# A dynamic 3x3 convolution on 8 cores: shorter normalising chain, features and shift in one projection, image 0's weights by tap column, and a new order of the engines

## The chip, the cores and the metric

One Trainium2 chip, 8 cores, all running the same program on 4 images each (32 images in all). There is no traffic between cores. The metric is the device time of the slowest core in microseconds; the median of three runs of the kernel before is 106.62 us (106.57 to 106.88).

## The reference, cut to what matters

```python
# x: (32, 256, 48, 48) fp32;  Cm = 64 middle channels, k = 3
xn  = groupnorm(x, G=32, eps=1e-5)                        # 8 channels a group
f   = relu(Wc @ xn + bc)                                  # (N, 64, 48, 48)
gk1 = relu(mean(xn, hw) @ Wc.T + bc)                      # (N, 64)
g   = gk1[:, :, None] * Wkk + bkk                         # (N, 64, 3, 3)
xm  = xn.reshape(N, C, 3, 16, 3, 16).max((3, 5))          # block maxima
sk  = relu(Wc @ xm + bc)                                  # (N, 64, 3, 3)
dynW = relu(Wck @ stack(g, sk) + bck)                     # (N, 64, 64, 3, 3)
y   = conv3x3(f, dynW)  (each image has its own weights) + b_ad
out = x + Wf @ y + bf                                     # (N, 256, 48, 48)
```

## The kernel before, in words

**Layout.** A core keeps its 4 images in SBUF (`X`): 128 partitions, two halves t of the channels, 2304 pixels. The 64 middle channels are held twice, in the lower 64 lanes for the even image rows and in the upper 64 for the odd ones. An image is cut in 3 chunks of 8 row pairs (c = 0, 1, 2; 384 columns of a PSUM bank). f is split in two fp16 parts, `f_hi` and `f_lo`, and so are the dynamic weights, `dyn_hi` and `dyn_lo`.

**What happens to an image n, in this order.** (1) Statistics. The mean and variance of half 0 come from two ScalarE passes (`own_mean` L448, `own_variance` L457), of half 1 either too or, for the images in `STRIPPED`, from six VectorE strips (`strip_stats` L659, L663). TensorE sums over the 8 channels of a group (`group_means` L883); ScalarE squares the deviations (`spread_square` L468 to L473); TensorE sums again (`group_squares` L894, L896); ScalarE adds the two halves and takes the root (`deviation` L479, L482); VectorE makes the reciprocal, corrects it by one Newton step and scales Wc by it (`normalise` L702 to L708), which gives `wcn_t`. (2) Block maxima: `outer_maxima` (L675) and `middle_maxima` (L681), for both halves, on VectorE; they don't need the statistics. (3) TensorE: `project` (L936), three chunks, gives f in PSUM; `project_shift` (L924) gives the bias and the gain; `project_features` (L911) the 9 pooled taps laid out in 12 slots. (4) ScalarE: `bias` (L494, L497), `f_high` (L513, for image 0 in chunks L505), `f_full` (L522). VectorE or POOL: `f_low` (L405), `pooled_features` (L714), `gain_part` (L721), `weight_sums` (L731, L734; on POOL L396, L399), `weights_high` (L686), `weights_low` (L693). (5) TensorE: `conv_first(n, c, kind)` (L954) is 3 matmuls of 128x128 weights; kind 0 is hi x hi, kind 1 needs `dyn_lo`, kind 2 needs `f_lo`. `conv_second(n, c)` (L966) is 12 matmuls of 64 columns for the neighbouring rows, which read copies of f shifted between the lane halves by DMA (`stack_high`, `stack_low`, issued by SP). (6) `y_out` (ScalarE L539 or VectorE L746) copies y to SBUF; `unit(n, c, t)` is two TensorE matmuls with Wf (L982) and two VectorE additions into `X` (L757); for the two units in `BY_ACT` ScalarE and POOL do it. (7) SP stores.

**What sets the order.** Nothing is planned while the kernel runs: every engine runs a list written out by hand (L991 to L1090 on TensorE, and the like elsewhere), each item behind its semaphore waits, so an engine that waits for one item does nothing of what stands behind it. SP's list holds all DMAs, loads included. Units use two pairs of PSUM banks in turn: `IN_F_PAIR` says which are in the banks that `project` uses too; a bank is taken again only when it was read (`take`). All small products share one bank, with a wait for the last reader (`small_bank_read`). `keep_warm(k)` (L850) is k matmuls of zeros whose result nobody reads, k from `WARM`. `output_weights` on POOL (L386) waits for `bias_products` (L857) on TensorE, and POOL's `f_low(0)` stands behind it.

## Time and profile before

| | before |
|---|---|
| median of 3 runs | 106.62 us |
| the profiled execution's own time | 107.13 us |
| its span on the slowest core (core 4) | 105.3 us |
| spans of the 8 cores | 103.7 to 105.3 us |
| TensorE busy | 93.1 us (88%) |
| VectorE busy | 79.2 us (75%) |
| ScalarE busy | 51.5 us (49%) |
| POOL busy | 30.4 us (29%) |
| bytes moved by DMA | 22.12 MB, mean 210 GB/s |
| mean granted TensorE clock of the 8 cores | 0.988 to 1.000 |

The span is what the trace covers on that core; 1.8 us of the execution's time lie outside it. Busy shares are means over stages: TensorE's 93.1 us hold 15.3 us of matmuls of zeros (L850), which do nothing for the result. To see what bounds the kernel the time has to be read stage by stage, and for TensorE by what it waited for in its written order.

### The profile page before, as it was taken

The numbers are of one execution on the slowest core, as the hardware profiler recorded it, in microseconds if no ns is written. First come the engines' busy times: TensorE is split into PE (matmuls) and PEld (weight loads), VectorE is DVE, ScalarE is ACT, GpSimd is POOL, SyncE is SP. The second block draws the span as 40 slices with busy tenths as digits, with TensorE's granted clock in tenths as the row PEclk, the third lists the DMA queues.
The fourth block names the chain that finished last, engine by engine and source line by source line (L and its number), as shares of the span: only waits on it lengthen the run. The fifth ranks groups of instructions, "written<-read, shape, count | busy, mean of one in ns | idle before, by whom it ended". The sixth has DMA issues, their size and how long they took to land.

```text
span 105.3 us, 1795 instructions; the slowest of 8 cores (103.7 to 105.3 us)
## 1 busy us (share of the span) xinstructions
PE 93.1 (88%) x664; PEld 46.1 (44%) x664; DVE 79.2 (75%) x132; ACT 51.5 (49%) x93; POOL 30.4 (29%) x30
## 2 busy tenths in 40 slices
PE   0399999996988999999999999999999699999830
PEld 0344545483544556434265444754245343534310
DVE  0377687969995999999914999958499786645680
ACT  5004934899997987689478942400066000010100
POOL 7304970049270005406057800000007900000000
PEclk9999999999999999999999999999999999999998
DMA  3969999999259935058973551633666058773765
GB/s 53 198 210 266 316 363 322 329 339 329 114 138 185 322 74 130 21 126 217 398 300 123 131 131 71 234 149 149 269 251 208 0 125 307 296 304 149 299 239 209
DMA packets 6183, 22.12 MB, mean 210 GB/s; under 512 B 672, under 2 KB 928, under 8 KB 5280
## 3 DMA queue, kind: packets, MB, share of 16 engines
q1 hardware_dynamic: 6176, 22.02, 65.2%
q8 instruction: 5, 0.08, 0.3%
q14 instruction: 2, 0.02, 0.0%
HBM read 9.81 MB, written 9.44 MB: 183 GB/s over the span
## 4 chain that ended last, share of the span: by engine, by line
PE 56%; DMA 21%; ACT 10%; SPq 3%; issue 2%; POOL 2%; DVE 2%; DVEq 1%; ACTq 0%
PE ps L982 19%; PE ps L954 15%; DMA X<-x 15%; PE ps L966 12%; PE ps L936 8%; DMA odd_stack<-f_lo 7%; ACT unused L448 4%; POOL f_lo L405 2%; ACT unused L457 2%; DVE X L757 2%; PE ps L911 2%; ACT f_hi L505 1%; ACT f L522 1%; SPq L321 1%; SPq L322 1%
## 5 line engine op out<-in xcount | busy, mean ns | idle before, releaser
L757 DVE SCALAR_TENSOR_TENSOR X<-ps,out_bias,X 128x384 f32<-128x384 f32 x44 | 24.6, 610 | 8.8 <-PE ps L982 8.8
L982 PE MATMUL ps<-Y,const 64*128 64x384 f32 x96 | 21.3, 528 | 2.0 <-issue 0.9
L936 PE MATMUL ps<-X,wcn_t 128*64 128x384 f32 x96 | 17.9, 494 | 0.2 <-DVE wcn_t L708 0.2
L448 ACT ACTIVATE unused<-X 128x2304 bf16<-128x2304 f32 x6 | 12.7, 2118 | 9.3 <-DMA X<-x 9.2
L850 PE MATMUL ps<-f_hi 128*32 128x448 f16 x68 | 15.3, 384 | 0.0
L539 ACT ACTIVATE Y<-ps 128x384 f32<-128x384 f32 x8 | 3.8, 490 | 21.3 <-PE ps L966 21.3
L675 DVE TENSOR_REDUCE feats<-X 128x6 f32<-128x1536 f32 x8 | 13.8, 1740 | 0.4 <-DMA X<-x 0.4
L405 POOL TENSOR_TENSOR f_lo<-f,f_hi 128x1152 f16<-128x1152 f32 x4 | 10.1, 2518 | 12.2 <-ACT f L522 12.2
L457 ACT ACTIVATE unused<-X,shift 128x2304 bf16<-128x2304 f32 x6 | 13.3, 2211 | 0.0
L982 PEld LDWEIGHTS ps<-Y,const 64*128 64x128 f32 x96 | 7.7, 185 | 10.8 <-issue 10.1
L421 POOL TENSOR_TENSOR X<-X,held 128x768 f32<-128x768 f32 x2 | 3.6, 1816 | 24.2 <-ACT held L552 24.2
L936 PEld LDWEIGHTS ps<-X,wcn_t 128*64 128x64 f32 x96 | 7.3, 136 | 6.8 <-issue 5.3
L850 PEld LDWEIGHTS ps<-f_hi 128*32 128x32 f16 x68 | 6.8, 104 | 6.9 <-issue 2.0
L966 PE MATMUL ps<-even_stack,dyn_hi 128*64 128x384 f16 x36 | 8.0, 332 | 0.2 <-DMA odd_stack<-f_lo 0.2
L513 ACT ACTIVATE f_hi<-ps,f_bias 128x1152 f16<-128x1152 f32 x3 | 3.7, 1226 | 9.2 <-PE ps L936 9.2
L966 PE MATMUL ps<-odd_stack,dyn_hi 128*64 128x384 f16 x36 | 8.0, 332 | 0.0
L966 PE MATMUL ps<-even_stack,dyn_lo 128*64 128x384 f16 x36 | 7.9, 328 | 0.0
L966 PE MATMUL ps<-odd_stack,dyn_lo 128*64 128x384 f16 x36 | 7.9, 328 | 0.0
L954 PE MATMUL ps<-f_hi,dyn_hi 128*128 128x384 f16 x36 | 7.5, 330 | 0.0
L954 PE MATMUL ps<-f_hi,dyn_lo 128*128 128x384 f16 x36 | 7.3, 330 | 0.0
L954 PE MATMUL ps<-f_lo,dyn_hi 128*128 128x384 f16 x36 | 7.3, 329 | 0.0
L681 DVE TENSOR_REDUCE feats<-X 128x3 f32<-128x768 f32 x8 | 7.3, 944 | 0.0
(93 smaller groups left out, 119.4 us busy)
## 6 DMA issues: line engine op xcount, KB each, us to landing
X<-x SPq DMA_DIRECT2D x7, 1152.0 KB, 15.3
out<-X SPq DMA_DIRECT2D x9, 768.0 KB, 4.3
out<-X SPq DMA_DIRECT2D x6, 384.0 KB, 2.4
X<-x SPq DMA_DIRECT2D x2, 576.0 KB, 11.2
even_stack<-f_hi SPq DMA_DIRECT2D x4, 169.0 KB, 2.6
odd_stack<-f_hi SPq DMA_DIRECT2D x4, 169.0 KB, 2.7
even_stack<-f_lo SPq DMA_DIRECT2D x4, 169.0 KB, 2.6
odd_stack<-f_lo SPq DMA_DIRECT2D x4, 169.0 KB, 3.6
```

The costliest lines, as they stand in the source:

```text
L405: nc.gpsimd.tensor_tensor(f_lo[inner], f32[:, n % 2], f_hi[inner], ALU.subtract) \
L448: nc.scalar.activation(unused[:], X[:, n, t, :], ACT.Identity, scale=1.0 / PIX, accum_out=feats[:, n, t, MEAN:MEAN + 1]).then_inc(act_mean, 1)
L457: nc.scalar.activation(unused[:], X[:, n, t, :], ACT.Square, scale=1.0 / SIDE, bias=shift[:, n, t:t + 1], accum_out=feats[:, n, t, VAR:VAR ...
L539: nc.scalar.activation(Y[:, n, CPIX * c:CPIX * (c + 1)], ps[:, conv_bank(n, c), 0:CPIX], ACT.Identity).then_inc(y_ready[n][c], 1)
L675: nc.vector.tensor_reduce(found[:, 0:K:K - 1], blocks[:, 0:K:K - 1], AX.XY, ALU.max).then_inc(maxima[n], 1)
L681: nc.vector.tensor_reduce(found[:, 1], blocks[:, 1], AX.XY, ALU.max).then_inc(maxima[n], 1)
L757: ins = nc.vector.scalar_tensor_tensor(out=rows, in0=ps[:, bank + q, 0:CPIX].rearrange("p (r w) -> p r w", w=SIDE), scalar=out_bias[:, t:t ...
L850: nc.tensor.matmul(ps[0:CM // 2, 1, 0:BANK - CM], zeros, f_hi[:, LAST, 0:1, 0:CM // 2].to_broadcast([P, (BANK - CM) // (CM // 2), CM // 2] ...
L936: mm = nc.tensor.matmul(ps[CM * h:CM * (h + 1), F_BANK + c, 0:CPIX], wcn_t[:, n, t, :], rows_of(n, t, c)[:, h], start=(t == 0), stop=(t == ...
L954: nc.tensor.matmul(ps[:, conv_bank(n, c), 0:CPIX], w[:, n, kx, 0:2, :].rearrange("p s o -> p (s o)"), f[:, n, r:r + CROWS, kx:kx + SIDE], ...
L966: mm = nc.tensor.matmul(ps[rows, conv_bank(n, c), 0:CPIX], w[:, n, kx, slot, :], f[:, n, r + CROWS * c:r + CROWS * (c + 1), kx:kx + SIDE], ...
L982: nc.tensor.matmul(ps[:, bank + q, 0:CPIX], wft[lanes, t, :], Y[lanes, n, CPIX * c:CPIX * (c + 1)], start=True, stop=True).then_inc(out_mm, 1)
```

## The change

* `spread_square` writes the negative group mean to both halves with one ScalarE instruction instead of three (one with an accumulator, one copy); `deviation` is one instead of two (root of variance + eps straight from PSUM). For that `group_means` and `group_squares` sum the two halves on TensorE: 4 instead of 2 and 8 instead of 4 matmuls in the code. `normalise` reads the variance from PSUM and has five VectorE instructions instead of four.
* Features and shift: 9 taps + 2 columns, each projected once per lane half. `project_both` for images 1 to 3; `project_shift` and `project_features` one behind the other for image 0. The slots are laid out afterwards by `pooled_features`, now 3 VectorE instructions instead of 1.
* Image 0's dynamic weights are made column by column (kx = 0, 1, 2) on VectorE, and its `conv_first` of kinds 0 and 1 is written as single `conv_tap`s.
* Half 1 of image 0 is loaded in 3 pieces instead of 2.
* `STRIPPED` is (0, 1) instead of (0, 2); `BY_ACT` is empty; `WARM` (46, 3, 7, 3) instead of (46, 4, 10, 8).
* All lists (SP, POOL, ScalarE, VectorE, TensorE) are in a new order.

```diff
-WARM = (46, 4, 10, 8)
+PIECES = 3
+WARM = (46, 3, 7, 3)
-        STRIPPED = (0, 2)
+        STRIPPED = (0, 1)
-        BY_ACT = [(0, 0, 0), (1, 2, 0)]
-        SUMS_ON_POOL = [0, 2]
-        SUMS_ON_DVE = [1, 3]
+        BY_ACT = []
+        SUMS_ON_POOL = [1, 2]
+        SUMS_ON_DVE = [3]
...
@@ SP @@
             stack_high(0)
+            stack_low(0)
             load(3, 0)
-            stack_low(0)
+            load(3, 1)
             stack_high(1)
             stack_low(1)
-            load(3, 1)
...
@@ POOL @@
             kernel_weights()
             output_weights()
-            weight_sums(0)
             f_low(0)
+            weight_sums(1)
             f_low(1)
-            add_held(0, 0, 0)
             weight_sums(2)
-            f_low(2)
-            add_held(1, 2, 0)
             f_low(3)
...
@@ spread_square, deviation @@
-                nc.scalar.activation(shares[:, 0:HALVES], stats(n)[:, 0], ACT.Identity, scale=-1.0,
-                                     accum_out=feats[:, n, 0, NEG:NEG + 1]).then_inc(neg_ready, 1)
-                act.wait_ge(neg_ready, 2 * n + 1)
+                nc.scalar.activation(feats[:, n, :, NEG], group_mean(n).to_broadcast([P, HALVES]), ACT.Identity,
+                                     scale=-1.0).then_inc(neg_ready, 1)
+                act.wait_ge(neg_ready, n + 1)
...
-                nc.scalar.activation(shares[:, HALVES:2 * HALVES], stats(n)[:, 1], ACT.Identity, bias=eps[:],
-                                     accum_out=norm[:, n, 0:1]).then_inc(var_ready, 1)
-                act.wait_ge(var_ready, n + 1)
-                nc.scalar.activation(norm[:, n, 1:2], norm[:, n, 0:1], ACT.Sqrt).then_inc(std_ready, 1)
+                nc.scalar.activation(norm[:, n, 4:5], group_variance(n), ACT.Sqrt, bias=eps[:]).then_inc(std_ready, 1)
...
@@ normalise @@
-                nc.vector.tensor_scalar(e, var, r0, r0, ALU.mult, ALU.mult).then_inc(norm_step, 1)
-                dve.wait_ge(norm_step, at + 2)
-                nc.vector.tensor_scalar(scale, e, -0.5, 1.5, ALU.mult, ALU.add).then_inc(norm_step, 1)
+                nc.vector.tensor_scalar(e, group_variance(n), EPS, r0, ALU.add, ALU.mult).then_inc(norm_step, 1)
+                nc.vector.tensor_scalar(half, r0, -0.5, None, ALU.mult).then_inc(norm_step, 1)
                 dve.wait_ge(norm_step, at + 3)
+                nc.vector.tensor_scalar(scale, e, half, 1.5, ALU.mult, ALU.add).then_inc(norm_step, 1)
+                dve.wait_ge(norm_step, at + 4)
...
@@ VectorE, the head @@
             outer_maxima(0, 0)
-            strip_stats(0, 0, 3)
+            strip_stats(0, 0, 1)
+            middle_maxima(0, 0)
+            strip_stats(0, 1, 3)
             strip_stats(0, 3, 6)
             outer_maxima(0, 1)
             normalise(0)
-            middle_maxima(0, 0)
             middle_maxima(0, 1)
+            gain_part(0)
+            pooled_features(0)
+            weight_sums_of_column(0)
+            weight_sums_of_column(1)
+            weights_high_of_column(0)
+            weights_high_of_column(1)
+            weights_low_of_column(0)
+            strip_stats(1, 0, 6)
+            outer_maxima(1, 0)
+            normalise(1)
+            weight_sums_of_column(2)
             middle_maxima(1, 0)
+            weights_high_of_column(2)
+            weights_low_of_column(1)
+            middle_maxima(1, 1)
+            weights_low_of_column(2)
+            outer_maxima(1, 1)
...
@@ TensorE, the head @@
             project_shift(0)
+            project_features(0)
             project(0, 2)
+            project(0, 1)
+            conv_tap(2, 0, 0)
+            project(0, 0)
+            keep_warm(WARM[3])
+            conv_tap(1, 0, 0)
+            group_means(1)
             bias_products()
-            project_features(0)
-            project(0, 1)
-            project(0, 0)
-            group_means(1)
-            keep_warm(WARM[3])
-            conv_first(0, 1, 0)
...
             group_squares(1)
+            conv_tap(0, 0, 0)      # and six more taps
...
+            project(1, 2)
+            project(1, 1)
+            conv_first(0, 1, 2)
+            conv_first(0, 2, 2)
+            conv_first(0, 0, 2)
...
+            project_both(1)
...
+            project(1, 0)
...
@@ TensorE, the end @@
+            unit(3, 1, 1)
+            unit(3, 1, 0)
+            conv_second(3, 0)
+            unit(3, 0, 0)
+            unit(3, 0, 1)
```

## Rows read from the trace of the kernel before

**Rows 1.** Busy time of the engines by stretch, with granted clock and DMA.
```profile
core 4: us, PE busy (x) PEld busy (x) DVE busy (x) ACT busy (x) POOL busy (x), PEclk, DMA share, GB/s
...
26.20:39.20 13.00, 12.13 (x95) 6.49 (x95) 11.65 (x20) 12.10 (x24) 3.10 (x2) 1.00 0.63 171
39.20:60.00 20.80, 20.66 (x170) 9.97 (x171) 16.91 (x22) 16.48 (x29) 9.71 (x5) 1.00 0.59 184
60.00:82.00 22.00, 21.78 (x166) 10.83 (x164) 18.90 (x29) 7.22 (x17) 2.61 (x3) 1.00 0.49 175
82.00:103.00 21.00, 17.73 (x109) 7.57 (x107) 14.13 (x26) 0.98 (x2) 2.43 (x1) 1.00 0.59 221
103.00:105.30 2.30, 0.00 (x0) 0.00 (x0) 0.00 (x0) 0.00 (x0) 0.00 (x0) 0.84 0.48 191
```

**Rows 2.** Chain that ended last, in order: start us, us, what.
```profile
32.30 6.88 DMA odd_stack<-f_lo
...
45.41 0.60 PE ps L954 x3
...
49.90 0.84 PE ps L982 x4
...
52.79 0.82 PE ps L911 x16
...
61.33 1.59 PE ps L954 x9
...
68.92 1.49 PE ps L982 x8
...
80.05 2.10 PE ps L966 x24
```

**Rows 3.** Timeline of the head: start, us, engine, line, operation, out<-in [idle <-releaser].
```profile
14.05 1.48 DVE L659 BATCH_NORM_STATS2 strips<-X 128x6 f32<-128x384 f32 x3 [0.36 <-DMA X<-x]
...
17.57 0.26 ACT L479 ACTIVATE shares<-ps,eps 128x2 f32<-128x2 f32 x1 [0.53 <-PE ps L896]
...
17.95 0.20 ACT L482 ACTIVATE norm<-norm 128x1 f32<-128x1 f32 x1
18.18 0.16 DVE L702 RECIPROCAL norm<-norm 128x1 f32<-128x1 f32 x1 [0.69 <-ACT norm L482]
18.39 0.27 DVE L704 TENSOR_SCALAR norm<-norm 128x1 f32<-128x1 f32 x1
...
18.88 0.35 DVE L708 TENSOR_SCALAR wcn_t<-const,norm 128x128 f32<-128x128 f32 x1
...
19.43 0.41 PE L924 MATMUL ps<-feats,wcn_t 128*64 128x2 f32 x8
...
27.10 0.56 DVE L686 TENSOR_SCALAR dyn_hi<-dyn_a 128x768 f16<-128x768 f32 x1
...
28.06 1.66 PE L954 MATMUL ps<-f_hi,dyn_hi 128*128 128x384 f16 x9
...
33.89 1.51 PE L936 MATMUL ps<-X,wcn_t 128*64 128x384 f32 x8 [0.18 <-DVE wcn_t L708]
```

**Rows 4.** Timeline around 41 us, POOL and VectorE.
```profile
40.72 2.68 POOL L405 TENSOR_TENSOR f_lo<-f,f_hi 128x1152 f16<-128x1152 f32 x1 [8.95 <-ACT f L522]
...
41.34 2.47 DVE L686 TENSOR_SCALAR dyn_hi<-dyn_a 128x768 f16<-128x768 f32 x1
```

**Rows 5.** Groups of instructions by shape: busy us, mean ns | idle before.
```profile
L757 DVE SCALAR_TENSOR_TENSOR X<-ps,out_bias,X 128x384 f32<-128x384 f32 x44 | 24.6, 610 | 8.8 <-PE ps L982 8.8
...
L675 DVE TENSOR_REDUCE feats<-X 128x6 f32<-128x1536 f32 x8 | 13.8, 1740 | 0.4 <-DMA X<-x 0.4
...
L681 DVE TENSOR_REDUCE feats<-X 128x3 f32<-128x768 f32 x8 | 7.3, 944 | 0.0
...
L721 DVE SCALAR_TENSOR_TENSOR dyn_a<-per_gain,gain,beside 128x768 f32<-128x768 f32 x4 | 4.5, 1123 | 0.0
...
L731 DVE TENSOR_TENSOR dyn_b<-const,pooled 128x768 f32<-128x768 f32 x2 | 1.9, 954 | 0.0
...
L714 DVE TENSOR_SCALAR pooled<-ps,f_bias 128x12 f32<-128x12 f32 x4 | 0.9, 228 | 1.7 <-PE ps L911 1.7
```

More of the change, by code:

```diff
@@ L786, in _ @@
[L786 to L788 removed]
+            outer_maxima(2, 0)
+            pooled_features(1)
+            gain_part(1)
+            middle_maxima(2, 1)
+            y_out(0, 2)
+            outer_maxima(2, 1)
+            unit(0, 2, 0)
+            normalise(2)
+            middle_maxima(2, 0)
+            unit(0, 2, 1)
             weights_high(1)
             weights_low(1)
[L791 to L793 removed]
@@ new lines, in _ @@
+            y_out(1, 0)
+            middle_maxima(3, 0)
+            f_low(2)
+            weights_low(2)
+            unit(1, 0, 0)
+            unit(0, 0, 0)
+            unit(1, 0, 1)
+            normalise(3)
+            unit(0, 1, 1)
+            outer_maxima(3, 1)
+            middle_maxima(3, 1)
+            unit(0, 0, 1)
+            gain_part(3)
+            pooled_features(3)
+            weight_sums(3)
+            unit(1, 2, 1)
+            unit(1, 2, 0)
+            y_out(1, 1)
+            weights_high(3)
@@ L1017, in _ @@
             conv_second(0, 1)
-            unit(0, 0, 1)
-            group_squares(2)
+            unit(0, 2, 0)
+            group_squares(2)
+            conv_second(0, 0)
+            unit(0, 2, 1)
+            unit(0, 1, 0)
+            project(2, 2)
+            project_both(2)
+            project(2, 1)
+            project(2, 0)
+            conv_first(1, 0, 0)
+            conv_first(1, 0, 1)
+            conv_first(1, 0, 2)
+            group_means(3)
+            conv_second(1, 0)
+            unit(0, 0, 0)
```

392 lines of the change are left out of this document (194 added, 198 removed).

## The prediction

> **What bounds the kernel now.** I read the busy time by stretch first [rows 1]. From 39.2 us on TensorE does nothing but useful work and is nearly gapless: 20.66 of 20.80 us, 21.78 of 22.00, then 17.73 of 21.00, of which 1.62 us lie behind its last matmul (101.38 us). That is 60.2 us of work and 2.0 us of gaps (0.14 + 0.22 + 1.65) in 62.2 us. VectorE is second, 16.91, 18.90 and 14.13 us in the same stretches, and it ends last: its last addition ends at 102.58 us, and the last store takes the 2.7 us to the end of the span. The chain that ended last [rows 2] says the same. It runs through TensorE's list from 39.2 us to the end, and before that through the DMA of `f_lo`, 32.30 to 39.2 us. The reader is to see two more things in that chain. A stage costs a fixed piece each time TensorE changes from one kind of matmul to another: one `conv_first` alone takes 0.60 us, three in a row 1.59, so 0.495 each and 0.11 for the change; a unit alone takes 0.84, two in a row 1.49, so a pair saves 0.19. And `project_features` takes 0.82 us for 6 useful columns. Before 39.2 us the list of TensorE is not full: it starts on image 0's projection at 19.43 us [rows 3] and its first `conv_first` starts at 28.06 us.
>
> So there are two questions: by when has TensorE done the set of work that stood done at 39.2 us (images 0 and 1 projected, features of both, the nine `conv_first` of image 0), and how long does the rest take. The profiled execution took 107.13 us, 0.51 above the median of 106.62; I work out a difference in that execution and put it on the median.
>
> **The normalising chain.** Its gain is on ScalarE: `deviation` had its first instruction start at 17.57 and the root at 17.95 [rows 3], and is now one, so about 0.33 us less; the negative mean loses an accumulator read, 0.05. Against it TensorE issues 8 instead of 4 and 16 instead of 8 tiny instructions: 8 take 0.41 us, 16 of another form 0.82 [rows 2, 3], so I put +0.13 and +0.24 (bounds 0 and +0.5 for both). VectorE has a fifth instruction: reciprocal to wcn_t took 18.18 to 18.88, of which 0.27 + 0.03 are an operation with two pointer scalars; now e 0.30, half 0.19, scale 0.25 to 0.30, so +0.2 (bounds 0 and +0.35). The sum is +0.1 to +0.2 us: the chain has fewer instructions on ScalarE and isn't shorter in time. That the change doesn't do what it says is thus part of my sum.
>
> **The load in three pieces.** The last three strips start at 14.05 us when the second half has landed and take 1.48 [rows 3]. With thirds only two strips wait for the last piece, at best -0.49 us. But `middle_maxima(0, 0)` (0.94 [rows 5]) now stands between the strips: outer maxima end at 11.18, six strips of 0.49 and 0.94 make 3.9, plus a short wait for the first piece, so the strips end at about 15.4 instead of 15.53. I take -0.1 (bounds -0.5 and +0.4). wcn_t of image 0 is then ready at 19.35 and TensorE starts at 19.55 (before 19.43).
>
> **The head on VectorE, which now sets it.** Durations from rows 3 and 5; a column is a third of 768 elements, of which 0.95 us for a sum and 0.56 for the high part have about 0.15 fixed, so 0.42 and 0.29 us (bounds 0.32 and 0.50 for a sum). From 19.35: `middle_maxima(0, 1)` to 20.3; `gain_part` waits for ScalarE's gain, 20.55 to 21.6; the three pooled instructions at 0.25, to 22.35; two column sums, four instructions, to 24.15; high parts to 24.75; a low part to 25.2; six strips of image 1 to 28.15 and their join to 28.5; `outer_maxima(1, 0)` (1.74) to 30.25; `normalise(1)` from 30.8, when ScalarE has the root.
>
> **The head on TensorE, in its list's order.** Features of image 0 wait for the maxima, done 20.75; two projections to 23.4 (8 instructions take 1.4 to 1.5 [rows 3]); `conv_tap(2, 0, 0)` waits for the first column until 24.5, and `project(0, 0)` stands behind it: to 26.15; zeros and a tap to 26.95. Then `group_means(1)` waits for the strips until 28.65: 1.7 us in which six ready taps stand behind the wait. Means, bias products, `group_squares(1)` (behind ScalarE's square) to 30.45; seven taps (1.66 us for 9 with the end of the last, 0.165 each) to 31.7. wcn_t of image 1 would be ready at 32.05, where it was 33.83 before. From there on the list is gapless but for 0.1 us: two projections, three `conv_first` of kind 2, nine taps, `project_both`, `project(1, 0)`: 8.2 us, to 40.45. So image 1 is normalised 1.8 us earlier and TensorE is still 1.25 us behind the 39.2 of before, as it has more left to do by then.
>
> **A hold-up that the new order makes.** `bias_products` now stands behind `group_means(1)`, so POOL's `output_weights` (0.56) starts at 29.65 and `f_low(0)` (2.2 to 2.7 us) runs from 30.25 to about 32.6, just across `normalise(1)`. What that does is seen at 41 us [rows 4]: VectorE's `dyn_hi`, 0.56 us by itself [rows 3], was issued at 41.34 while POOL's L405 ran until 43.40, and ended at 43.81, 0.41 behind it. No row shows `normalise` beside a POOL instruction, so I bound it: nothing, or all five instructions held until 32.6, +1.8. I take that only wcn_t, the one wide operation, is held: ready at 32.9 instead of 32.05, +0.8. The set of before is then done at 41.2: **+2.0 us for the head**.
>
> The Trainium skill ("SBUF — State Buffer", section "Who interferes with whom") states that VectorE and GpSimd share one port pair as an exclusive lock, taken by a VectorE instruction with two SBUF inputs or in a two-port mode, and that the loser is blocked for the whole instruction. By that rule, the trace agrees: 0.56 us became 2.47. By it too, the one-element operations would go free and wcn_t be held, which is the value taken above; were there no such lock, the head would be +1.25.
>
> **The rest, from the same point on.** In the new list I counted groups of the same kind between that point and the end. `conv_first` stands in 7 groups where the chain showed 18: 11 x 0.11 = -1.2. Eleven units follow another unit directly, where it was four or five: 6.5 x 0.19 = -1.25. Projections stand in 3 groups for 6: -0.3. `project_both` for images 2 and 3 is 8 instructions (0.41) instead of 24 (0.82 + 0.34), -1.5, less +0.7 for the sums over halves, of which half falls to images 2 and 3 and is partly hidden: together -0.8; I take -0.6. That makes -3.35. Against it stand gaps. I laid all five lists out from 41.2 us with the durations above (a unit 1.1 us on VectorE: two of 610 ns with 0.57 to the next [rows 5]) and found TensorE waiting: for `y_out(0, 2)` and wcn_t of image 2, 0.8 in four places; for ScalarE's `f_full(2)` ahead of `unit(0, 0, 0)`, 0.85; for the stack DMA of image 2, 0.3; for banks and y, 0.4; for `y_out(3, 0)` at the end, 0.7, as now no unit stands between the last convolution and its own units. That is 3.05 where 2.0 was: +1.05. The stack of image 0, the chain's 6.88 us, is now issued ahead of the load of image 3 and lands with some 4 us in hand, so the DMA leaves the path; what is late in its place is VectorE's head. Loading image 3 earlier takes away 1.46 us of ScalarE's waiting at 52 us, which was on nobody's path.
>
> **The sum.** +2.0 (head) - 3.35 (fewer changes, smaller projections) + 1.05 (gaps) = -0.3 us. The laying out itself, done instruction by instruction, ended at 101.7 for VectorE instead of 102.58, -0.9, since two of the waits overlap. I take the middle, -0.6: a span of 104.7, and **106.0 us** on the median.
>
> VectorE gets 48 additions instead of 44 (+2.4), one more y copy (+0.55), an `f_low` (about +1.4), pooled +2, normalising +0.8, columns +1: it would go to some 84 us busy, as about 4.5 us of hold-ups by POOL of the kind of rows 4 fall away with POOL's work. In 40 to 70 us it then has hardly a gap: cover for a late VectorE is gone there.
>
> **The rivals.**
> 1. *Forecast*, 106.0 us; 0.43.
> 2. *No hold-up.* POOL's f_low(0) is done before wcn_t is asked for, or doesn't hold it: -0.8, and strips 0.3 earlier: -0.3. For it: it needs only 0.8 us of difference in two lists. Against: rows 4. 104.9 us; 0.20.
> 3. *VectorE becomes the bound* from 40 to 100 us, and of the 2.75 us saved on changes of kind TensorE waits off all but the part that the forecast's gaps hold. Then half of it, 1.4, is lost, less what the laying out had in hand (0.6): 106.0 + 0.8 = 106.8, no change. For it: VectorE at 84 us. Against: in the last 20 us it had 14.13 of 21.00 [rows 1]. 0.17.
> 4. *Slower: POOL holds the whole normalising chain*, of image 1 (f_low(0), +1.05 over the forecast) and of image 2 (f_low(1) at 45.6 to 47.9 beside `normalise(2)`, +0.9). It decides when the first reciprocal is held and not only wcn_t: 107.9 us. For it: two such meetings in the new order, none before. Against: in rows 4 it is a wide operation that was held. 0.12.
> 5. *Slower: TensorE's clock.* It has 1.7 us without work and then 1.6 us of tiny products in 3.5 us. The granted clock was 1.00 in every stage of before and 0.84 in the last 2.30 us, which have no matmul [rows 1]. If it fell to 1.2 GHz from 30.5 to 34 us, some 1.8 us: 107.8. Against: 1 us without work at 25.2 us of before left it at 1.00. 0.08.
>
> **How the numbers follow.** A measurement of this kernel can tell about 0.3% (0.32 us) from none. The forecast's own range is 105.1 to 106.9; three quarters of it are faster, a sixth the same. Faster 0.43 x 0.75 + 0.20 + 0.02 = 0.54; slower 0.20 of rivals 4 and 5, 0.04 of the forecast and 0.04 of rival 3 = 0.28; same the rest, 0.18. The range of 104.6 to 107.8 holds rivals 2 and 3, the forecast, and the near half of 4 and 5.
>
> **What would show it right or wrong.** `group_means(1)` starts near 28.6 us and TensorE has a gap of about 1.7 us ahead of it; wcn_t of image 1 has a long duration (about 1.1 us) or a gap ahead of it, and ends at 32.9; TensorE has projected image 1 at about 41.2; the chain before 41 us runs through VectorE, with no DMA in it; singles and pairs of units keep 0.84 and 1.49; TensorE's gaps from 41 us on sum to about 3 us; its last matmul ends near 100.8. I am wrong if the point at 41.2 is off by over 1 us, if the pairs aren't cheaper, or if VectorE is without gaps to the end.

## The result, and the profile after

The kernel with the change takes **116.81 us** (median of 4 runs, 116.55 to 117.19) where the kernel before, beside it on the same chip, takes 106.68: 1.094 times as long, interval 1.090 to 1.098. I forecast 106.0 us and a range that ended at 107.8; the result is 9 us outside it. The profiled execution took 116.64 us, its span is 114.9 us on core 6, and the other cores' spans are 113.9 to 114.8.

A plain caution for all that follows: the granted clock of a pair of cores can fall or stay from one execution to the next, in both kernels, so the ratios below compare executions without such a difference between their cores, and the first set of runs below, where half of the cores of the kernel before fell too (116.1 us there), is read core by core and not by its times.

The stretches of the kernel after, core 6 (columns as in [rows 1]):

```profile
core 6: us, PE busy (x) PEld busy (x) DVE busy (x) ACT busy (x) POOL busy (x), PEclk, DMA share, GB/s
...
14.00:24.00 10.00, 8.58 (x77) 4.59 (x76) 7.70 (x20) 5.39 (x10) 0.64 (x1) 1.00 1.01 334
24.00:25.00 1.00, 1.00 (x8) 0.31 (x4) 1.00 (x3) 1.00 (x3) 0.00 (x0) 0.87 0.89 332
25.00:28.00 3.00, 2.27 (x19) 1.09 (x16) 2.96 (x6) 2.26 (x5) 0.00 (x0) 0.81 0.50 154
...
29.00:35.00 6.00, 6.00 (x24) 2.59 (x25) 4.97 (x13) 5.25 (x7) 2.17 (x1) 0.50 0.47 111
...
39.20:60.00 20.80, 20.80 (x161) 10.45 (x159) 17.07 (x29) 17.77 (x26) 9.64 (x5) 0.81 0.43 130
60.00:82.00 22.00, 22.00 (x140) 10.98 (x140) 16.81 (x26) 5.45 (x9) 2.35 (x1) 0.81 0.34 124
82.00:103.00 21.00, 20.96 (x123) 9.77 (x119) 14.38 (x27) 0.98 (x2) 0.00 (x0) 0.81 0.61 221
```

Read the column of the clock first. It was 1.00 in every stage of [rows 1] that has matmuls. Here it is 1.00 until 24 us, falls in the 25th microsecond to 0.81 (between the two levels of 1.2 and 2.4 GHz), goes on down to 0.50, the 1.2 GHz, from 29 to 35 us (on three of the other cores the mean of that stretch is 0.50 too, on four it is 0.63), and is 0.81 again from 36 us to the end. Then read TensorE: from 39.2 us on it is busy 20.80 of 20.80, 22.00 of 22.00 and 20.96 of 21.00 us. It has next to no gaps, because every other engine has become quick beside it. The mean granted clocks of the eight cores are 0.830 to 0.837.

The chain that ended last shows the same in the prices of known pieces:

```profile
31.91 4.71 PE ps L990 x16
...
48.60 1.80 PE ps L1050 x8
...
61.05 3.66 PE ps L1009 x18
```

A pair of units is 1.80 us where [rows 2] has 1.49, and 1.49 / 0.81 = 1.84. Sixteen projecting matmuls at 31.91 took 4.71 us; at the full clock 16 take 2.82 (below). 83% of this chain is TensorE (10 points of it are the matmuls of zeros of the start). Of the gaps that I had summed only the one for `y_out(3, 0)` at the end is left: 0.74 us ahead of the last eight matmuls, where I had 0.7.

VectorE is not the bound; its groups by shape cost what they cost in [rows 5], but for two:

```profile
L795 DVE SCALAR_TENSOR_TENSOR X<-ps,out_bias,X 128x384 f32<-128x384 f32 x48 | 26.6, 611 | 12.5 <-PE ps L1050 12.3
...
L730 DVE SCALAR_TENSOR_TENSOR dyn_a<-per_gain,gain,beside 128x768 f32<-128x768 f32 x4 | 5.4, 1353 | 2.1 <-ACT gain L499 2.1
...
L743 DVE TENSOR_TENSOR dyn_a<-dyn_a,dyn_b 128x768 f32<-128x768 f32 x1 | 2.9, 2861 | 0.0
```

`gain_part` has a mean of 1353 ns for 1123 in [rows 5]; one of its four took 2354 ns. The second half of `weight_sums(3)` takes 2861 ns; its first half, of the same size, takes 0.96 us in a run below. That is a second, smaller cause, hidden here by the first.

The head on both engines in the timeline (start us, us, engine, line, operation):

```profile
20.20 2.82 PE L990 MATMUL ps<-X,wcn_t 128*64 128x384 f32 x16
23.47 0.32 PE L1022 MATMUL ps<-f_hi,dyn_hi 128*128 128x384 f16 x1 [0.46 <-DVE dyn_hi L764]
23.73 1.69 PE L990 MATMUL ps<-X,wcn_t 128*64 128x384 f32 x8
...
27.24 0.44 PE L932 MATMUL ps<-feats,const 64*64 64x1 f32 x8 [0.73 <-DVE feats L662]
...
28.93 2.23 POOL L413 TENSOR_TENSOR f_lo<-f,f_hi 128x1152 f16<-128x1152 f32 x1
...
29.89 0.16 DVE L702 RECIPROCAL norm<-norm 128x1 f32<-128x1 f32 x1 [1.29 <-ACT norm L484]
...
30.65 0.59 DVE L709 TENSOR_SCALAR wcn_t<-const,norm 128x128 f32<-128x128 f32 x1
```

Up to 24 us, at the full clock, the head is as forecast or better: image 0's features wait 0.74 us and go at 19.98 (forecast 20.75; the maxima end at 19.55, and what ends the wait is ScalarE's gain at 19.83, as both use the bank of the small products), `group_means(1)` starts at 27.24 behind a gap (forecast 28.6), and wcn_t of image 1 is ready at 31.24 (forecast 32.9), although what stands ahead of it already ran slowly. The 24 projecting matmuls of image 0, with one tap between, run from 20.20 to 25.42 us, and the clock goes down while the last eight run. In [rows 3] and around them the same 24 go 8 at 19.69, 1 at 22.26 and 15 at 22.49, with the bias products (0.60) and the features (0.69 and 0.32) between, until 25.26.

### The profile page after: what moved, and what is told of

It is laid out like the page before. It is cut to its first block, busy times and chain, and to the rows that moved or that the text cites. A ratio compares the mean times of both kernels' runs of the same rounds, so it can differ in the third digit from the quotient of the medians.

```text
span 114.9 us, 1785 instructions; the slowest of 8 cores (113.9 to 114.9 us)
## 1 busy us (share of the span) xinstructions
PE 103.7 (90%) x647; PEld 50.8 (44%) x647; DVE 83.4 (73%) x158; ACT 48.0 (42%) x72; POOL 23.6 (21%) x27
## 4 chain that ended last, share of the span: by engine, by line
PE 83%; DVE 7%; issue 2%; DMA 2%; ACT 1%; DVEq 1%; ACTq 0%
PE ps L1050 19%; PE ps L1009 16%; PE ps L990 14%; PE ps L1034 13%; PE ps L898 10%; PE ps L1022 4%; DVE strips L658 2%; DMA const<-consts 2%; PE ps L947 2%; PE ps L944 2%; PE ps L932 1%; PE ps L959 1%; DVE X L795 1%; PE ps L889 1%; DVE dyn_b L757 1%
## 5 line engine op out<-in xcount | busy, mean ns | idle before, releaser
L795 DVE SCALAR_TENSOR_TENSOR X<-ps,out_bias,X 128x384 f32<-128x384 f32 x48 | 26.6, 611 | 12.5 <-PE ps L1050 12.3
L1050 PE MATMUL ps<-Y,const 64*128 64x384 f32 x96 | 23.1, 599 | 0.8 <-ACT Y L541 0.7
L990 PE MATMUL ps<-X,wcn_t 128*64 128x384 f32 x96 | 21.3, 591 | 0.0
L1050 PEld LDWEIGHTS ps<-Y,const 64*128 64x128 f32 x96 | 9.4, 215 | 9.6 <-issue 9.1
L898 PE MATMUL ps<-f_hi 128*32 128x448 f16 x59 | 13.6, 391 | 0.0
L990 PEld LDWEIGHTS ps<-X,wcn_t 128*64 128x64 f32 x96 | 7.9, 161 | 10.4 <-issue 9.0
L413 POOL TENSOR_TENSOR f_lo<-f,f_hi 128x1152 f16<-128x1152 f32 x3 | 6.8, 2271 | 21.0 <-ACT f L524 21.0
L1034 PE MATMUL ps<-odd_stack,dyn_hi 128*64 128x384 f16 x36 | 9.3, 374 | 0.0
L1034 PE MATMUL ps<-even_stack,dyn_hi 128*64 128x384 f16 x36 | 9.3, 374 | 0.0
L404 POOL TENSOR_TENSOR dyn_b<-const,pooled 128x768 f32<-128x768 f32 x2 | 3.8, 1909 | 16.2 <-DVE pooled L723 16.2
L730 DVE SCALAR_TENSOR_TENSOR dyn_a<-per_gain,gain,beside 128x768 f32<-128x768 f32 x4 | 5.4, 1353 | 2.1 <-ACT gain L499 2.1
```

Source lines behind the costliest of these rows:

```text
L413: nc.gpsimd.tensor_tensor(f_lo[inner], f32[:, n % 2], f_hi[inner], ALU.subtract) \
L730: nc.vector.scalar_tensor_tensor(out=dyn_a[:, n], in0=per_gain[:], scalar=gain[:, n:n + 1], in1=beside[:], op0=ALU.mult, op1=ALU.add).then ...
L795: ins = nc.vector.scalar_tensor_tensor(out=rows, in0=ps[:, bank + q, 0:CPIX].rearrange("p (r w) -> p r w", w=SIDE), scalar=out_bias[:, t:t ...
L898: nc.tensor.matmul(ps[0:CM // 2, 1, 0:BANK - CM], zeros, f_hi[:, LAST, 0:1, 0:CM // 2].to_broadcast([P, (BANK - CM) // (CM // 2), CM // 2] ...
L990: mm = nc.tensor.matmul(ps[CM * h:CM * (h + 1), F_BANK + c, 0:CPIX], wcn_t[:, n, t, :], rows_of(n, t, c)[:, h], start=(t == 0), stop=(t == ...
L1034: mm = nc.tensor.matmul(ps[rows, conv_bank(n, c), 0:CPIX], w[:, n, kx, slot, :], f[:, n, r + CROWS * c:r + CROWS * (c + 1), kx:kx + SIDE], ...
```

## The experiments

The question is why the clock falls, in one step to 0.81 and in another to 0.50, and what is left at the full clock. Each of the five sets below ran on a chip of its own, with the kernel before beside it. Four theories. *Zeros*: the new `WARM` has fewer of them. *Gaps*: TensorE's pieces without work (0.74, 0.46, 0.73 us) or the tiny products at 27 to 29.5 us pull the clock down. *Current*: real operands, packed more tightly at the start of the projections, do. *No clock at all*: VectorE and POOL cost the time anyhow.

### First set: zeros in the gaps

`e1_zeros_all_gaps` is the kernel after with zeros in each gap of the head, `e2_zeros_before_24us` with those ahead of 24 us, `e3_zeros_after_26us` with those behind 26 us, `e4_before_fewer_zeros` the kernel before with the new `WARM`.

```diff
 e1, e2:  -WARM = (46, 3, 7, 3)
          +WARM = (46, 4, 9, 3)
 e1, e2:  project_shift(0)
          +keep_warm(3)
 e1, e2:  project(0, 1)
          +keep_warm(2)
 e1, e3:  conv_tap(1, 0, 0)
          +keep_warm(5, 0)
          group_means(1)
          bias_products()
          +keep_warm(4, 0)
 e4 (kernel before):  -WARM = (46, 4, 10, 8)
                      +WARM = (46, 3, 7, 3)
```

> The changed kernel with matmuls of zeros in every gap of TensorE between 16 and 29 us (3 after project_shift(0), 2 ahead of the first conv_tap, 5 ahead of group_means(1), 4 behind the bias products, WARM 4 and 9 for 3 and 7). Theory G (the gaps of the head bring the granted clock down, first to 0.81 at 24 us and then to 0.50 at 28.5): clock 0.98 or more on all cores, 105 to 106.5 us. Rival L (the real load, denser and alike on all cores, brings it down, and gaps are innocent): 0.81 from 24 us on stays, only the 0.50 stretch goes, 114 to 115.5 us.

> The changed kernel with zeros only in the gaps ahead of 24 us (after project_shift(0), ahead of the first conv_tap, WARM 4 and 9); the gap at 26 to 27 us stays. Theory G in its narrow form (the gap at 19.3 to 20.0 and the onset of real fp32 matmuls behind it start the 0.81): no 0.81 at 24 us; the 0.50 stretch at 28.5 to 35 may stay, 106 to 108 us. Rival L: 0.81 from 24 us, 116 us or more.

> The changed kernel with zeros only in the gap at 26 to 29 us (5 ahead of group_means(1), 4 behind the bias products). Both theories: the 0.50 stretch at 28.5 to 35 us goes (it follows the gap and the tiny products), worth 2 to 3 us; the 0.81 that begins at 24 us, ahead of these zeros, stays: 113.5 to 115 us. If 0.81 goes too, it belongs to the later gap: 106 us or less.

> The kernel before with the changed one's numbers of zeros (46, 3, 7, 3 instead of 46, 4, 10, 8). Theory G: gaps at 16.9, 18.9 and 26.9 to 28 us appear, the clock falls below 0.9 in some or all cores, 110 to 116 us. Rival L: the load is the old one, the clock stays at 0.99, 106.6 us.

Measured: 116.91, 117.29, 116.51 and 116.12 us, beside 116.11 for the kernel before on that chip. By cores: in the profiled execution of `e1` all eight lie at 0.848 to 0.856. Of `e2`, core 7 (same columns as above):

```profile
26.00:30.00 4.00, 3.09 (x33) 2.33 (x31) 3.02 (x5) 2.32 (x6) 1.13 (x2) 0.74 0.39 102
30.00:35.00 5.00, 5.00 (x18) 1.91 (x19) 4.51 (x13) 4.87 (x6) 1.61 (x1) 0.50 0.46 102
```

And of `e3`, core 6:

```profile
26.00:30.00 4.00, 4.00 (x27) 1.93 (x24) 3.66 (x6) 2.89 (x7) 0.26 (x1) 0.84 0.40 105
30.00:35.00 5.00, 4.99 (x36) 2.53 (x36) 2.97 (x10) 3.41 (x6) 2.49 (x2) 0.81 0.28 67
```

So there are **two falls**. The 0.50 goes when the wait and the tiny products behind 26 us are filled with zeros, and stays when only the earlier gaps are filled. The 0.81 stays in all three. And where in `e3` one pair of cores (2 and 3) kept 0.999 and 0.994, its spans were 105.0 and 107.1 us, beside 113.1 to 114.5 on the six others in the same execution: the 0.81 alone is the larger part of the loss. `e4` says nothing, since two to six of its cores fell and so did four of the kernel before.

### Second set: operands of zero

`z1_before_zero_weights`, `z2_after_zero_weights` and `z3_after_zeros_26us_zero_weights` (the last with the zeros of `e3`), with the kernel after again as `r1_after_again`.

```diff
-nc.vector.tensor_scalar(wct[:], wct[:], bnd[:, 4:5], None, ALU.mult)                # Wc
+nc.vector.tensor_scalar(wct[:], wct[:], 0.0, None, ALU.mult)
-nc.gpsimd.tensor_scalar(wft[:], wft[:], bnd[:, 5:6], bnd[:, 13:14], ALU.mult, ALU.mult)  # Wf
+nc.gpsimd.tensor_scalar(wft[:], wft[:], 0.0, bnd[:, 13:14], ALU.mult, ALU.mult)
```

> The changed kernel unchanged, beside the kernel before on the same chip. Theory K (the change makes the fall to 0.81 likelier): its cores fall in more runs than those of the kernel before, which here fall in some; ratio between 1.00 and 1.10. Rival M (the chip of the first comparison was in another state for the one kernel than for the other by chance): the same share of cores falls in both, ratio 1.00 to 1.02.

> The kernel before with the projection weights Wc and Wf multiplied by zero (so f, the pooled features and the result lose their data; all instructions and transfers stay). Theory P (the 0.81 clock is drawn by the load that real operands make on TensorE): no core falls to 0.81, 106.5 to 107 us. Rival S (a state of the chip that has nothing to do with operands): some cores fall, about 116 us.

> The changed kernel with Wc and Wf multiplied by zero. Theory P: no 0.81, but the stretch at 0.50 from 29 to 35 us stays (it follows the gap at 26 us), so the change is compared with the kernel before at the full clock but for that: 107 to 108.5 us, where the hand sum without any fall was 106.0. Rival S: 115 us or more.

> The changed kernel with 5 matmuls of zeros ahead of group_means(1) and 4 behind the bias products, Wc and Wf multiplied by zero. Theory P: the clock is 1.00 throughout; 105 to 106.5 us, 1.5 to 2.5 us less than without the zeros. Rival (the new order is no better even at the full clock): 106.6 or more.

| | us | against before, interval |
|---|---|---|
| r1, after again | 117.1 | 1.098 (1.094 to 1.102) |
| z1, before, zero weights | 106.95 | 1.002 (1.000 to 1.004) |
| z2, after, zero weights | 111.5 (109.9 to 111.8) | 1.038 (1.028 to 1.047) |
| z3, z2 and zeros behind 26 us | 108.5 | 1.017 (1.013 to 1.021) |

Zero weights do nothing to the kernel before. In the kernel after they take away the 0.81 on every core of every execution, with the same instructions in the same order and the same gaps. So gaps and missing matmuls of zeros alone don't bring it; the operands' values have to be there too, and `e1` shows that it comes with the gaps filled. Whose operands it takes, those of the projections or of the convolutions behind them, isn't separated, as zero Wc makes both zero. The 0.81 was about 6 us of the 10.4 in this set (117.1 to 111.5, 6.5 by the ratios). The 0.50 stays in `z2` (core 4: 0.50 from 30 to 35 us), where it costs 2 to 3 us (111.5 to 108.5; 2.2 by the ratios). What is left at the full clock, 108.5 against 106.95, is 1.6 us of the schedule itself, and it is against my forecast of a gain. `z2` lies above its range, and of what I had put on `z3` the rival's side holds.

The Trainium skill, "TensorE: Matmul & The Clock Gate", Part 1, describes such a third state: a peak-current limiter takes the clock to 13/16, it depends on the data, and operands that are all zero don't trip it. The level agrees with the 0.81 of the kernel after, the data with `z2`. It tells of whole dies; here a fall or its absence always came to a pair of cores (0 and 1, 2 and 3, 4 and 5, 6 and 7), down to a single pair of the eight cores, and the measurement decides.

**What is left at the full clock.** The timeline of `z3`, core 5:

```profile
39.14 2.35 DVE L730 SCALAR_TENSOR_TENSOR dyn_a<-per_gain,gain,beside 128x768 f32<-128x768 f32 x1
39.19 1.49 POOL L404 TENSOR_TENSOR dyn_b<-const,pooled 128x768 f32<-128x768 f32 x1 [7.64 <-DVE pooled L723]
...
51.10 2.35 DVE L730 SCALAR_TENSOR_TENSOR dyn_a<-per_gain,gain,beside 128x768 f32<-128x768 f32 x1
51.15 1.49 POOL L404 TENSOR_TENSOR dyn_b<-const,pooled 128x768 f32<-128x768 f32 x1 [5.51 <-DVE pooled L723]
...
73.82 2.35 POOL L413 TENSOR_TENSOR f_lo<-f,f_hi 128x1152 f16<-128x1152 f32 x1 [18.39 <-ACT f L524]
74.12 2.86 DVE L743 TENSOR_TENSOR dyn_a<-dyn_a,dyn_b 128x768 f32<-128x768 f32 x1
```

`gain_part`, 1.02 us alone, takes 2.35 twice: `pooled_features`, one place ahead of it on VectorE, is just what POOL's `weight_sums` waits for, so the two start together. (In the kernel after this happened once and not twice.) `weight_sums(3)` on VectorE (0.96 alone) takes 2.86 across POOL's `f_low(3)`. That is 1.33 + 1.33 + 1.90 = 4.6 us of VectorE. In its chain:

```profile
55.17 0.92 PE ps L1050 x4
56.09 1.34 issue
57.42 0.92 PE ps L1050 x4
58.34 3.08 PE ps L1009 x18
...
74.00 1.54 PE ps L1050 x8
75.54 0.01 DVEq L793
75.55 1.46 issue
77.01 2.19 DVE X L795 x4
```

The additions at 77.01 stand behind the held instruction, which ends at 76.98. The Trainium skill, "SBUF — State Buffer", section "Who interferes with whom", makes an instruction with two SBUF inputs a party to the lock shared with GpSimd, and the trace agrees: each of the three has two (2.35 for 1.02, 2.86 for 0.96), while the block maxima, with one, keep theirs beside POOL (0.94 us, 944 ns in [rows 5]). Two inputs are not the only way to be held, though: `dyn_hi` of [rows 4] has one. What TensorE made of it, in the stretches of `z3`:

```profile
39.20:60.00 20.80, 18.09 (x156) 9.61 (x153) 20.12 (x28) 17.57 (x25) 8.80 (x5) 1.00 0.49 154
60.00:82.00 22.00, 20.63 (x159) 10.81 (x158) 19.39 (x34) 4.48 (x8) 2.35 (x1) 1.00 0.42 153
82.00:103.00 21.00, 18.91 (x126) 9.16 (x123) 14.10 (x26) 1.47 (x3) 0.00 (x0) 1.00 0.73 266
```

Its last matmul ends at 102.09 us, so from 39.2 us on it has 57.6 us of work and 5.3 us of gaps, where the kernel before had 60.2 and 2.0.

### Third set: which part of the head, and the meetings

`t1_zeros_all_gaps_again` is `e1` on another chip. `t2_before_without_head_zeros` is the kernel before with gaps in its head. `t3_new_order_of_head` is the kernel after with one projection ahead of the features and two behind, and nine taps ahead of `group_means(1)`, meant to fill the wait there. `t4_no_meetings_zero_weights` is `z3` with the three meetings removed.

```diff
 t2 (kernel before):  -WARM = (46, 4, 10, 8)
                      +WARM = (46, 0, 0, 0)
 t3:   project_shift(0)
      +project(0, 2)
       project_features(0)
      -project(0, 2)
       project(0, 1)
      -conv_tap(2, 0, 0)
       project(0, 0)
      (and nine taps ahead of group_means(1), column 2's weights earlier on VectorE,
       4 matmuls of zeros ahead of project(1, 2))
 ...
 t3, t4:  -pooled_features(1)
           gain_part(1)
          +pooled_features(1)            # image 2 likewise
 t3, t4:  -SUMS_ON_POOL = [1, 2]
          +SUMS_ON_POOL = [1, 2, 3]      # and no weight_sums(3) on VectorE
```

> The changed kernel with matmuls of zeros in every gap between 16 and 29 us, once more, to be read beside runs of the kernel before whose cores keep 1.00 (in the first call they didn't). Theory G (TensorE's gaps and the onset of real operands behind them make the cores fall to 0.81): clock 0.98 or more, 107.5 to 109 us. Rival L (the new order's load itself does): 0.81 from 24 to 27 us on, 116 us or more, while the kernel before stays at 106.7.

> The kernel before with WARM (46, 0, 0, 0): no matmuls of zeros behind 16 us, so TensorE has gaps of about 0.7, 1.9 and 1.7 us at 16.3, 17.5 and 26.4, longer than those of the changed kernel. Theory G: it falls to 0.81 on most cores, 114 us or more, and to 0.50 for a while behind 26 us. Rival L: no 0.81; a stretch at 0.50 behind 26 us may come, 107 to 110 us.

> The changed kernel with TensorE's head in another order, nothing left out: project(0, 2) ahead of project_features(0), all ready taps of image 0 ahead of group_means(1), column 2's weights ahead of outer_maxima(1, 0), 4 matmuls of zeros ahead of project(1, 2); and VectorE's gain_part(1), gain_part(2) ahead of the pooled features and weight_sums(3) on POOL, so that POOL and VectorE don't meet. Theory G: no gap between 18.8 and 28 us, so no 0.81 and no 0.50: 104.5 to 106.5 us, faster than both. Rival L: still 0.81, 113 to 116 us.

> As z3 (the changed kernel with 5 and 4 matmuls of zeros at 26 to 29 us, Wc and Wf multiplied by zero), and gain_part(1), gain_part(2) ahead of the pooled features, weight_sums(3) on POOL. Theory H (at the full clock the new order is late because POOL holds VectorE up three times: L730 at 39.1 and 51.1 us, 2.35 instead of 1.02 us, and L743 at 74.1, 2.86 instead of 0.96): each becomes short and the time falls by 1.5 to 3 us from z3's 108.8, to 106 to 107.3. Rival T (TensorE's list has those 3 us in hand): within 0.5 us of z3.

`t1`: 116.27 us, and in each of its 8 executions one or two of the four pairs fell and the others stayed at 0.97 to 1.00 with spans of 104 to 108 us. The kernel before beside it took 106.74 to 106.84 in four executions, and in a fifth, with one pair fallen, 115.63. So the fall is a matter of odds, and both kernels are within its reach; the change moves the odds: outside the first and the third set no core of the kernel before fell in 41 executions, and every execution of the kernel after had six or eight fallen cores.

`t2`: 109.65 us (1.028, 1.025 to 1.030), and no core at 0.81. Its core 3:

```profile
19.00:24.00 5.00, 4.39 (x34) 2.57 (x35) 3.05 (x5) 4.84 (x8) 0.36 (x1) 0.66 1.01 335
...
30.00:35.00 5.00, 4.61 (x26) 2.08 (x24) 4.58 (x5) 1.50 (x3) 1.58 (x1) 0.66 0.73 190
```

Gaps with real operands behind them gave stretches at the lower level, and not the 0.81; with the gaps themselves they cost 2.8 us. With `e1` that speaks against *gaps* for the larger fall. `t3`: 116.81 (1.094), all cores at 0.829 to 0.840. Nothing was gained: its 24 projecting matmuls stand more tightly (4.35 us), and it didn't fill the wait that it was meant to, since TensorE waits 1.09 us for `f_hi` in the middle of the taps and 0.54 us ahead of `group_means(1)`, and 30 to 35 us are at 0.50 again.

`t4`: 105.67 us, **0.989** (0.987 to 0.992). Against `z3` that is -2.9 us for three moved steps (-3.0 by the ratios, as the chips differ), and -1.3 against `z1`: at the full clock and without these three meetings the new order is faster than the old. Not all of the 2.9 is the meetings' own: two operations of 0.96 us also left VectorE with `weight_sums(3)`. And one meeting came in their place: `dyn_hi(3)`, 0.55 us alone, takes 1.64 at 75.89 us across POOL's `f_low(3)` (74.89 to 77.12).

### Fourth and fifth set: the density of the projections

Still open was why the same 24 matmuls bring the fall in one order and not in another. `d1_before_projections_in_a_row` does to the kernel *before* the one thing that I suspected; `d2_after_soft_onset`, `d3_after_zeros_and_spaced` and `d4_spaced_no_meetings` undo it in the kernel after, the first by arriving at the projections with the clock low, the others with zeros between them.

```diff
 d1 (kernel before):  -bias_products()
                      -project_features(0)
                       project(0, 1)
                       project(0, 0)
                      +bias_products()
                      +project_features(0)
 d2:  -WARM = (46, 3, 7, 3)
      +WARM = (46, 0, 0, 3)
 d3, d4: as e1, and  project(0, 2)
                    +keep_warm(5)
                     project(0, 1)
 d4:  also the edits of t4 against the meetings
```

> The kernel before with one edit: bias_products and project_features(0) behind the three projections of image 0, so that 24 fp32 matmuls with real operands stand in 4.2 us in a row instead of 5.5 (the changed kernel has them in 5.0 us, t3 in 4.3). Theory D (what trips the fall to 0.81 is how densely TensorE works on real operands in the first microseconds behind the zeros): cores fall from 24 to 26 us in most runs, 114 us or more. Rival E (the load of the other engines or the later list does it): as the kernel before, 0 or 1 run in 5, 106.7 to 108.5 us.

> The changed kernel with WARM (46, 0, 0, 3): no zeros at 15.7 and 17.1 us, so that image 0's projection starts at the granted clock 0.50, as it did in the kernel before without its zeros. Theory D: real operands then come at half the rate, no fall to 0.81, two stretches at 0.50 and 110 to 112.5 us, faster than the changed kernel's 116.8. Rival E: 0.81 as before, 117 to 119 us.

> The changed kernel with zeros in all gaps (as e1 and t1) and 5 more between project(0, 2) and project(0, 1), which spreads the 24 real matmuls over some 6 us. Theory D: falls in fewer runs than t1 (where all 8 had a fall, on 1 or 2 of the 4 pairs of cores): most runs without one, 108 to 109.5 us. Rival E: as t1, 116.

> As d3, with gain_part(1), gain_part(2) ahead of the pooled features and weight_sums(3) on POOL. Theory D with H: no fall in most runs and POOL holds nothing up, 105.5 to 107 us, as fast as the kernel before or faster. Rival E: 115 us.

`d1`: **123.49 us** against 107.07, 1.156 (1.152 to 1.159), all cores at 0.817 to 0.849 in all four executions. Two items moved in the old kernel's list cost 16 us. Its core 6:

```profile
20.09 4.21 PE L936 MATMUL ps<-X,wcn_t 128*64 128x384 f32 x24
...
25.88 0.23 DVE L714 TENSOR_SCALAR pooled<-ps,f_bias 128x12 f32<-128x12 f32 x1 [3.67 <-PE ps L911]
...
26.49 2.80 PE L850 MATMUL ps<-f_hi 128*32 128x448 f16 x8
...
30.31 2.56 DVE L686 TENSOR_SCALAR dyn_hi<-dyn_a 128x768 f16<-128x768 f32 x1
...
33.02 3.04 PE L954 MATMUL ps<-f_hi,dyn_hi 128*128 128x384 f16 x9 [3.73 <-DVE dyn_hi L686]
```

```profile
19.00:23.00 4.00, 4.00 (x31) 1.91 (x31) 3.14 (x6) 3.94 (x6) 0.00 (x0) 1.00 0.99 334
23.00:24.00 1.00, 1.00 (x8) 0.30 (x4) 0.00 (x0) 0.91 (x3) 0.00 (x0) 0.89 1.13 357
24.00:26.00 2.00, 1.84 (x22) 1.51 (x20) 0.12 (x1) 1.97 (x4) 0.55 (x1) 0.81 0.94 350
26.00:37.00 11.00, 7.01 (x25) 3.12 (x26) 10.79 (x10) 5.33 (x11) 6.19 (x3) 0.53 0.66 202
```

The reader is to see both falls here: 0.89 while the row of 24 still runs, 0.81 behind it, then 0.53 on average for 11 us in which TensorE was busy only 7.01; the eight zeros that took 1.69 us at 26.44 in the kernel before take 2.80. Not all of the 16 us is the clock's. The features come later, VectorE waits 3.67 us for them, its `dyn_hi` is held by POOL (2.56 us for 0.56), and TensorE waits 3.73 us for it: the first `conv_first` starts at 33.02 instead of 28.06 us. How much of that would stay at the full clock isn't known, as `d1` wasn't run with zero weights. The fall itself starts between 23 and 24 us, ahead of all this.

`d2`: 112.94 (1.054, 1.048 to 1.060), no core at 0.81; the projections themselves ran at 1.2 GHz (16 in 5.24 us). `d3`: 110.94 (1.036, 1.033 to 1.039), no core at 0.81 and its clocks 0.97 to 1.00, with the meetings still in. `d4`: 107.41 (1.004, 1.000 to 1.007), the same without them, -3.5 us; in one of its ten executions one pair fell. `d2`, `d3` and `d4` lie 0.4 to 1.4 us above the ranges that I had put on them; the zeros cost time of their own (five of them 1.12 us between two projections). The fifth set looked for fewer of them: `f1_light_work_between` puts bias products and features between the projections as before did, `f2_fewer_zeros` keeps fewer zeros.

```diff
 f2:  -WARM = (46, 3, 7, 3)
      +WARM = (46, 3, 8, 3)
       project_shift(0)
      +keep_warm(2)
       project_features(0)
       project(0, 2)
      +keep_warm(4)
       project(0, 1)
 ...
       conv_tap(1, 0, 0)
      +keep_warm(4, 0)
       group_means(1)
       bias_products()
      +keep_warm(3, 0)
 f1, f2:  also the edits of t4 against the meetings
 f1:  WARM = (46, 3, 9, 3);  project_shift(0), project(0, 2), bias_products(), project_features(0),
      keep_warm(3), project(0, 1), project(0, 0), nine taps, group_means(1),
      group_squares(1), keep_warm(7)
```

> The changed kernel with nothing left out and no meetings of POOL and VectorE (as d4), and its head on TensorE spread by useful light work: bias_products, project_features(0) and 3 matmuls of zeros between project(0, 2) and project(0, 1); the nine ready taps ahead of group_means(1); 7 zeros ahead of project(1, 2). 24 real fp32 matmuls in some 5.9 us. Theory D: no fall, 105 to 106.3 us, faster than the kernel before. Rival (the nine taps directly behind the projections are real work too, and trip it as in t3): 115 us.

> As d4 with fewer matmuls of zeros in the head (2 behind project_shift(0), 4 between project(0, 2) and project(0, 1), none ahead of the first tap, 4 and 3 around group_means(1)), so TensorE's head is about 0.8 us shorter: 24 real matmuls in some 5.5 us, about as in the kernel before. Theory D: falls are as rare as in the kernel before, 106 to 107.2 us. Rival (the zeros that were taken out kept the clock up): falls in half the runs, 114 us or more, or a stretch at 0.50.

`f1`: 109.23 (1.023, 1.019 to 1.028), between what theory and rival had said. No 0.81, but its taps were spent before `group_means(1)`, and the 0.50 came behind 1.41 us of waiting and the tiny products (0.54 on average from 30 to 35 us on core 5). `f2`: **105.82 us** (105.71 to 106.02), 0.991 of the kernel before (0.987 to 0.994), all cores at 0.988 to 1.000 in five executions. This is the version that beats both kernels, the kernel before by 0.9%. Core 2 of it:

```profile
21.16 1.53 PE L990 MATMUL ps<-X,wcn_t 128*64 128x384 f32 x8
22.62 0.93 PE L898 MATMUL ps<-f_hi 128*32 128x448 f16 x4
23.48 1.51 PE L990 MATMUL ps<-X,wcn_t 128*64 128x384 f32 x8
24.92 0.34 PE L1022 MATMUL ps<-f_hi,dyn_hi 128*128 128x384 f16 x1
25.19 1.51 PE L990 MATMUL ps<-X,wcn_t 128*64 128x384 f32 x8
```

```profile
39.00:60.00 21.00, 20.24 (x171) 10.74 (x168) 19.58 (x35) 18.18 (x25) 8.81 (x5) 1.00 0.57 172
60.00:82.00 22.00, 21.17 (x162) 11.15 (x162) 17.26 (x33) 4.48 (x8) 5.49 (x3) 1.00 0.51 179
```

It is not free of meetings either: `dyn_hi(3)` takes 1.63 us for 0.55 at 75.94 us, across POOL's `f_low(3)`.

The runs side by side, by how image 0's 24 real matmuls stand (us from the first to the last in the profiled execution):

| kernel | set | us | between them | fell to 0.81 |
|---|---|---|---|---|
| d1 | 4 | 4.2 | nothing | all cores, 4 of 4 executions |
| t3 | 3 | 4.35 | features | all cores, 3 of 3 |
| e1 | 1 | 5.0 | zeros, a tap | all cores, 2 of 2 |
| e2, e3 | 1 | 5.0 | zeros or a gap, a tap | all cores in 2 of 8, three pairs in 6 |
| t1 (the same kernel as e1) | 3 | 5.0 | zeros, a tap | two pairs in 5 of 8, one pair in 3 |
| after, r1 | the result, 2 | 5.2 | a gap, a tap | all cores in 7 of 9, three pairs in 2 |
| e4 | 1 | 5.5 | bias products, features | one to three pairs in 4 of 4 |
| before | all | 5.6 | bias products, features | two pairs in all 3 executions of set 1, one pair in 1 of 5 of set 3, none in the other 41 |
| f2 | 5 | 5.5 | zeros, a tap | none in 5 |
| f1 | 5 | 5.8 | products, features, zeros | none in 7 |
| d3, d4 | 4 | 6.2 | zeros twice, a tap | one pair in 1 of 14 |
| z2, z3, t4 | 2, 3 | as after | as after | none; weights are zero |

Within a set, and so on one chip, more cores fell the closer the 24 stand, with the one pair of `d4` as the exception. Across chips the order doesn't hold (`e1` and `t1` are one kernel), and I claim no boundary between the lines. What is shown is that the order of TensorE's items around the projections decides: `d1` against the kernel before, and `t3` against `t1`. That it is how densely real operands come, and not something else that these moves bring with them, is my reading of the table and not shown. Nor is it shown that the zeros of `d3`, `d4`, `f1` and `f2` are the cure: no version of the new kernel that falls ran on their two chips, and on the chip of `f1` and `f2` nothing fell at all.

## Why the prediction was wrong, by its steps

* **The clock (rival 5, 0.08, and everything else at 1.00).** This is the step that failed. All terms were worked out at the full clock, and the one rival about it had only the 0.50 stretch. That it does come, where I had put it (30.5 to 34; it was 29 to 35), the trace shows, and it costs 2 to 3 us where I had 1.8. The fall to 0.81 for the whole rest was in no step. I had weighed gaps ("1 us without work at 25.2 us of before left it at 1.00"), the wrong thing: I moved the bias products and the features out from between the projections and costed that at the time of those instructions alone. `d1` shows that this one move brings every core of the old kernel to 0.81; with the waits that it makes it costs 16 us there.
* **What the fall does to the sum.** From 39.2 us to its last matmul `z3` has 57.6 us of TensorE work and 5.3 us of gaps, the kernel after 70.5 us and 0.8; 57.6 / 0.81 = 71. The fall adds 12.9 us of work and swallows 4.5 of gaps. So the causes don't add: the parts above (6, 2 to 3, and 1.6 us) hold for the order in which I took them away, and with the fall in place taking the meetings away gained nothing that can be seen (`t3`).
* **The hold-ups (rivals 2 and 4).** I put +0.8 on wcn_t of image 1 beside `f_low(0)`. It was held 0.24 us in the kernel after (0.59 for 0.35) and not at all in `z3`, where POOL was done 0.02 us after it began. The one-element operations ahead of it ran at 0.14 to 0.22 us across POOL's `f_low(0)`, so rival 4 doesn't hold, and rival 2's condition is the one that came true in `z3`. But I let "about 4.5 us of hold-ups" fall away, and 4.6 us stood at three other places. I had the row that shows such a meeting [rows 4] and looked for it only in the head.
* **The head, +2.0.** Mis-sized, and my point at 41.2 is off by over 1 us, as I had said would show me wrong: in `z3`, with two more sets of zeros, `group_means(1)` starts at 27.82 (forecast 28.6), wcn_t is ready at 31.88 (32.9) and `project(1, 0)` ends at 39.71 (41.2). The head cost about +0.5, not +2.0. Of the 1.5 us, 0.8 is the hold-up that wasn't there, 0.2 lies ahead of it and 0.4 to 0.5 in the list behind it, which took 7.8 us where I had 8.2.
* **Fewer changes of kind, -3.35.** Near: pairs are at 1.49 and six `conv_first` in 3.08 (0.51 each), and TensorE's work behind the point where that set of work is done fell from 60.2 us to 57.1 in `z3`, 3.1 less.
* **Gaps, 3.05.** Mis-sized: 5.3 us with the meetings (`z3`), 2.6 with these three gone (`f2`, from 39 us to the end of its last matmul at 99.47). I had put the meetings at nothing in this term.
* **VectorE at 84 us (rival 3).** It is not without gaps to the end: 14.1 of 21 us from 82 us on in `z3`. What it costs at the full clock it costs by the three held instructions. Its busy time is 83.4 in the kernel after and 84.1 in `z3`, but 4.6 of the latter are hold-ups, so 79.5 are its own work. The number 84 came out near by luck: my terms on top of 79.2 add up to 82.9 and not to 84, with no hold-up in them, so they are 3.4 us too large; which one was I didn't take apart.
* **The forecast of -0.6 itself.** It fails at the full clock too. Up to its last matmul `z3` has +0.5 (head) - 3.1 (work) + 3.3 (gaps) = +0.7 us where I had -0.3, and it takes 1.6 us more than the kernel before with zero weights. A head put 1.5 us too long hid part of gaps put 2.2 us too short. `t4` (105.67, zero weights) and `f2` (105.82, real ones) lie 0.2 to 0.3 us under my 106.0, but they are other kernels, with three meetings taken away, so that agreement doesn't speak for the sum.
